# Setup order, shared copies and the last tile of a two-branch sequence kernel

## The edit

Loads are reordered and the wait for small tensors is split in two. In the setup, Wq's transposes come ahead of xT, the projections and squares for the first norms come between the weight jobs, and the factors' transpose comes before seven of the eight p products instead of at the end (on bank MI). VectorE makes both parts of four of the eight splits and copies the first four heads of p. In the last tile, scores are issued ahead of the attend of the tile before, whose turn goes to the PJ banks; a reciprocal on VectorE moves behind the softmax; the output is made and stored in two parts, three tiles and then one. The loop's order for all other tiles stays.

```diff
@@ -256,6 +258,12 @@
         def xT_bank(s):
             return BK[0] if s > 0 else MI
+        def turn_banks(g):
+
+            if g == NSEQ * NT - 2:
+                return [PJ[0][:, :], PJ[1][:, :]]
+            return [SC[:, 0:BANK], SC[:, BANK:2 * BANK]]
+
         def v_jobs(s, j):
             if j > 0:
@@ -273,11 +281,13 @@
-        SPLIT_JOBS = (1, 2, 3, 4, 5, 6, 9, 10)
+        SPLIT_JOBS = (0, 1, 3, 4, 5, 6, 9, 10)
+        ACT_HI = (0, 1, 9, 10)
+        SMALL_JOB = 2
         SETUP = [BK[0][:, :], BK[1][:, :], SC[:, 0:BANK], SC[:, BANK:2 * BANK]]
         def split_dst(n, hi):
-            cols = {1: 0, 2: BANK, 3: HW, 4: HW + BANK, 9: 2 * HW, 10: 2 * HW + BANK}
+            cols = {0: 0, 1: BANK, 3: HW, 4: HW + BANK, 9: 2 * HW, 10: 2 * HW + BANK}
             if n in cols:
                 t, c = (w_hi if hi else w_lo), cols[n]
             else:
@@ -288,12 +298,12 @@
         @block.sync
         def _(sp):
             sp.dma_start(xs[0][:, :, :], x[0].rearrange("(j p) d -> p j d", p=P)).then_inc(x_in[0], 16)
-            sp.dma_start(wg_in[:, :], Wg).then_inc(small_loaded, 16)
+            sp.dma_start(wq_in, Wq.rearrange("(h e) c -> e h c", h=H)).then_inc(wq_loaded, 16)
+            sp.dma_start(wg_in[:, :], Wg).then_inc(ffn_loaded, 16)
             for n, w in enumerate((Wr, Wkf, Wvf)):
-                sp.dma_start(ffn_in[:, n, :], w).then_inc(small_loaded, 16)
+                sp.dma_start(ffn_in[:, n, :], w).then_inc(ffn_loaded, 16)
+            sp.dma_start(wk_in, Wk.rearrange("(h e) c -> e h c", h=H)).then_inc(wk_loaded, 16)
             sp.dma_start(bg_all[:, :], bg.partition_broadcast(P)).then_inc(small_loaded, 16)
-            sp.dma_start(wq_in, Wq.rearrange("(h e) c -> e h c", h=H)).then_inc(wq_loaded, 16)
-            sp.dma_start(wk_in, Wk.rearrange("(h e) c -> e h c", h=H)).then_inc(wk_loaded, 16)
             sp.dma_start(gain_all[:, :], gain.partition_broadcast(P)).then_inc(small_loaded, 16)
             sp.dma_start(mu[:, 0:1], mu_r.rearrange("(p o) -> p o", o=1)).then_inc(small_loaded, 16)
             sp.dma_start(mu[:, 1:2], mu_k.rearrange("(p o) -> p o", o=1)).then_inc(small_loaded, 16)
@@ -326,15 +336,20 @@
                         spread_factors((j + 1) % 2, s * NT + j + 2)
             sequences(run)
+            last_out = out[NSEQ - 1].rearrange("(j p) d -> p j d", p=P)
             sp.wait_ge(y_ready, NSEQ)
-            sp.dma_start(out[NSEQ - 1].rearrange("(j p) d -> p j d", p=P), y[:, :, :]).then_inc(y_out, 16)
-            sp.wait_ge(y_out, 16 * NSEQ)
+            sp.dma_start(last_out[:, 0:NT - 1, :], y[:, 0:NT - 1, :]).then_inc(y_out, 16)
+            sp.wait_ge(y_ready, NSEQ + 1)
+            sp.dma_start(last_out[:, NT - 1, :], y[:, NT - 1, :]).then_inc(y_out, 16)
+            sp.wait_ge(y_out, 16 * (NSEQ + 1))
         V_BEFORE_EXP = (0, 1, 3)
         DVE_MASKS = (1, 2, 3)
         PE_MASKS = tuple(j for j in range(NT) if j not in DVE_MASKS)
-        NSMALL = 16 * 8
+        NSMALL = 16 * 4
+        NFFN = 16 * 4
         GAINED = (5, 6)
+        HEAD_P = 4 + HB
         @block.tensor
@@ -343,14 +358,14 @@
             def setup_job(n):
                 need(pe, setup_read, n - 3)
                 pb = SETUP[n % 4]
-                if n == 0:
+                if n == SMALL_JOB:
                     for i in range(3):
...
                 elif n < 5:
-                    w = (wq_in, wk_in)[(n - 1) // 2]
+                    w, half = (wq_in, n) if n < SMALL_JOB else (wk_in, n - 3)
                     for i in range(HB):
-                        last = pe.transpose(pb[:, i * D:(i + 1) * D], w[:, (n - 1) % 2 * HB + i, :], ident[:, :])
+                        last = pe.transpose(pb[:, i * D:(i + 1) * D], w[:, half * HB + i, :], ident[:, :])
                 elif n < 7:
                     for i in range(HB):
                         h = (n - 5) * HB + i
@@ -389,6 +404,8 @@
             def r_stage(s):
                 pe.wait_ge(xrk_ready, s + 1)
                 pe.wait_ge(decay_ready, s + 1)
+                if s == 0:
+                    pe.wait_ge(factorsT_ready, 1)
                 for j in range(NT):
                     last = pe.matmul(MI[:, j * D:(j + 1) * D], xr[:, j * P:(j + 1) * P], small_wT[:, 0:D],
                                      start=True, stop=True)
@@ -437,9 +454,10 @@
             def turn(b, g):
                 pe.wait_ge(att_a_ready, g + 1)
                 pe.wait_ge(att_b_ready, g + 1)
+                banks = turn_banks(g)
                 for half in range(2):
-                    for h in range(half * HB, (half + 1) * HB):
-                        last = pe.transpose(SC[:, h * P:(h + 1) * P], att[b][:, h, :], ident[:, :])
+                    for i in range(HB):
+                        last = pe.transpose(banks[half][:, i * P:(i + 1) * P], att[b][:, half * HB + i, :], ident[:, :])
                     last.then_inc(attT_filled, 1)
             def attend(s, par, j):
@@ -480,38 +498,40 @@
             pe.wait_ge(ident_ready, 2)
+            pe.wait_ge(wq_loaded, 16)
+            setup_job(0)
+            setup_job(1)
             xT_stage(0, 0)
-            pe.wait_ge(small_loaded, NSMALL)
-            setup_job(0)
-            pe.wait_ge(wq_loaded, 16)
-            setup_job(1)
-            setup_job(2)
+            pe.wait_ge(ffn_loaded, NFFN)
+            setup_job(SMALL_JOB)
             pe.wait_ge(wk_loaded, 16)
-            pe.wait_ge(setup_read, 1)
-            z_stage(0, 0)
             setup_job(3)
             setup_job(4)
+            pe.wait_ge(xlo_ready, 1)
+            pe.wait_ge(setup_read, 2)
+            project(0, 0, 0, (0, 1))
+            pe.wait_ge(setup_read, SMALL_JOB + 1)
+            z_stage(0, 0)
+            setup_job(5)
+            setup_job(6)
+            pe.wait_ge(setup_read, 5)
+            project(0, 0, 2, (2, 3))
             pe.wait_ge(consts_ready, 1)
             gate_stage(0)
-            setup_job(5)
-            setup_job(6)
-            pe.wait_ge(xlo_ready, 1)
-            pe.wait_ge(setup_read, 5)
-            project(0, 0, 0, range(4))
             pe.wait_ge(wo_loaded, 16)
...
             pe.wait_ge(wv_loaded, 16)
-            pe.wait_ge(setup_read, 7)
-            p_stage(0, 0, (0, 1), 4)
             setup_job(9)
-            p_stage(0, 0, (2, 3), 6)
             setup_job(10)
-            p_stage(0, 0, range(HB, H), 8)
+            p_stage(0, 0, (0,), 4)
+            pe.wait_ge(rms_ready, 1)
+            pe.wait_ge(decay_ready, 1)
+            pe.transpose(MI[0:NR, 0:P], rms[0][:, :], ident[:, :]).then_inc(factorsT_filled, 1)
+            p_stage(0, 0, range(1, H), 5)
             pe.wait_ge(setup_read, 11)
             project(0, 0, H + 4, (4, 5))
             pe.wait_ge(masks_ready, 4)
-            factorsT_stage(0, 1)
             def run(s, par, last_s):
                 for j in range(NT):
@@ -525,13 +545,15 @@
                     if nxt:
                         project(np_, nj, job(s, j, 1), (1,))
+                    if not nxt:
+                        pe.wait_ge(proj_read, v_jobs(s, j))
                     if g > 0:
...
                         project(np_, nj, job(s, j, 2), (2,))
-                    if j > 0:
+                    if j > 0 and nxt:
                         attend(s, par, j - 1)
-                    elif s > 0:
+                    elif j == 0 and s > 0:
                         attend(s - 1, 1 - par, NT - 1)
                     if j == 1:
                         v_stage(s)
@@ -553,6 +575,8 @@
                                              stop=(j not in PE_MASKS or h % HB == HB - 1))
                         last.then_inc(scores_filled, 1)
+                    if not nxt:
+                        attend(s, par, j - 1)
                     makes_p = j >= 2 and not last_s
                     if j == 0:
                         r_stage(s)
@@ -585,6 +609,7 @@
             sequences(run)
             turn(1, NSEQ * NT - 1)
+            pe.wait_ge(sg_ready, NSEQ)
             attend(NSEQ - 1, 1, NT - 1)
@@ -592,12 +617,7 @@
         def _(act):
             def setup_hi_stage(n):
                 act.wait_ge(setup_filled, n + 1)
-                if n in GAINED:
-                    act.wait_ge(small_loaded, NSMALL)
-                    act.activation(split_dst(n, True), SETUP[n % 4], ACT.Copy, scale=gain_all[:, 0:1])\
-                        .then_inc(setup_hi, 1)
-                else:
-                    act.activation(split_dst(n, True), SETUP[n % 4], ACT.Copy).then_inc(setup_hi, 1)
+                act.activation(split_dst(n, True), SETUP[n % 4], ACT.Copy).then_inc(setup_hi, 1)
             def norm_stage(s):
                 act.wait_ge(var_ready, s + 1)
@@ -675,10 +695,10 @@
                     act.wait_ge(proj_filled, first_job + i + 1)
                     act.activation(p_raw[par][:, h, :], PJ[h % 2][:, :], ACT.Copy).then_inc(proj_read, 1)
-            def squares(b, first_job, k):
+            def squares(b, first_job, k, dst=squared):
```

(86 more changed lines are left out.)

## What the kernel has to compute

```python
xn = layernorm(x)
q, k, v = (xn @ W.T per head for W in (Wq, Wk, Wv)); g = sigmoid(xn @ Wg.T + bg)
q = rms_norm(q) * qk_gain; k = rms_norm(k)
# in each chunk of 64
y_in = softmax(mask(q @ k.T / sqrt(128))) @ v
kv = k.T @ v; gamma = prod(g over the chunk)
# over the chunks
yc = q @ state; state = state * gamma + kv
s = (y_in + yc) @ Wo.T
xr, xk = mixes of xn and xn shifted by one position (mu_r, mu_k)
f = sigmoid(xr @ Wr.T) * (relu(xk @ Wk.T)**2 @ Wv.T)
x = x + s * silu(f)
```

## Baseline

| | before |
|---|---|
| median of 3 runs | 980.67 us (980.35 to 983.02) |
| the profiled execution | 983.5 us, its span 981.7 us |
| TensorE matmul busy | 921.4 us, 94% |
| VectorE / ScalarE / GpSimd busy | 866.2 / 745.7 / 602.1 us |
| chain that ended last | PE 54%, DVE 26%, ACT 10%, issue 3%, DMA 3% |
| matmul of attend (L454), mean | 280 ns |

### Its profile

The page is one execution under the profiler, slowest core; times in us unless marked ns, Lnnn a source line. Parts: engine busy times, 40 slices in busy tenths (PEclk is TensorE's granted clock), DMA queues, the critical chain, the costliest instruction groups (busy, mean ns, idle before and its releaser), DMA issues.

```text
span 981.7 us, 17942 instructions
## 1 busy us (share of the span) xinstructions
PE 921.4 (94%) x5820; PEld 781.4 (80%) x5820; DVE 866.2 (88%) x1368; ACT 745.7 (76%) x3113; POOL 602.1 (61%) x511
## 2 busy tenths in 40 slices
PE   5899999999999999999999999999999999999995
PEld 4688887887878888887887887788787887888785
DVE  4399898988989899898989989899998989989895
ACT  5787878778787887878788787877878788787761
POOL 1275674856567485675757567485665757567482
PEclk9999999999999999999999999999999999999997
DMA  4132222223132132222213222132313213212220
GB/s 115 44 108 87 77 87 97 66 87 119 45 119 87 50 115 87 82 82 108 91 51 120 79 84 87 45 119 87 119 44 109 98 44 120 86 66 87 87 101 19
DMA packets 40988, 83.67 MB, mean 85 GB/s; under 512 B 3512, under 2 KB 32576, under 8 KB 32704
## 3 DMA queue, kind: packets, MB, share of 16 engines
q1 hardware_dynamic: 40896, 82.53, 23.5%
HBM read 77.80 MB, written 4.72 MB: 84 GB/s over the span
## 4 chain that ended last, share of the span: by engine, by line
PE 54%; DVE 26%; ACT 10%; issue 3%; DMA 3%; POOL 2%; SPq 1%; POOLq 0%; ACTq 0%; DVEq 0%
PE PJ L412 24%; PE OUT L454 9%; PE SC L551 6%; PE OUT L462 6%; DVE r_sig L851 5%; PE SC L442 5%; ACT vp L695 3%; DVE p_q L935 3%; POOL att L1109 2%; DVE total L983 2%; DVE own L976 2%; ACT xn L611 2%; ACT wqk_in L681 2%; DVE woT L891 2%; DMA factors<-factors_hbm 2%
## 5 line engine op out<-in xcount | busy, mean ns | idle before, releaser
L681 ACT ACTIVATE wqk_in<-PJ 128x128 f32<-128x128 f32 x1024 | 271.2, 297 | 13.0 <-PE PJ L412 11.2
L681 ACT ACTIVATION_READ_ACCUMULATOR wqk_in<-PJ 128x1 f32 x1024 | 232.2, 229 | 0.0
L1109 POOL TENSOR_TENSOR att<-own,inv_total 64x512 f32<-64x512 f32 x64 | 94.9, 1483 | 187.9 <-DVE inv_total L985 187.9
L412 PE MATMUL PJ<-w_hi,xT_hi 128*128 128x512 f32 x384 | 180.7, 471 | 14.0 <-ACT vp L695 12.7
L412 PE MATMUL PJ<-w_lo,xT_hi 128*128 128x512 f32 x384 | 151.9, 396 | 0.0
L412 PE MATMUL PJ<-w_hi,xT_lo 128*128 128x512 f32 x384 | 151.8, 395 | 0.0
L935 DVE TENSOR_TENSOR p_q<-p_raw,factors 128x512 f32<-128x512 f32 x128 | 127.8, 1038 | 23.6 <-DMA factors<-factors_hbm 23.3
L1076 POOL TENSOR_TENSOR wo_in<-p_q,q_decay 128x512 f32<-128x512 f32 x96 | 126.8, 1340 | 34.3 <-DVE p_q L935 34.3
L1087 POOL TENSOR_TENSOR v_lo<-wv_in,v_hi 128x512 fp32r<-128x512 f32 x96 | 124.4, 1315 | 19.2 <-ACT v_hi L633 19.2
L551 PEld LDWEIGHTS SC<-xT,p_q 128*128 128x128 f32 x1024 | 124.5, 192 | 9.9 <-DVE p_q L935 3.8
L454 PEld LDWEIGHTS OUT<-vp,attT 128*128 128x128 f32 x1024 | 126.9, 196 | 6.3 <-issue 0.8
(11 more groups left out here) (144 smaller groups left out, 1941.1 us busy)
## 6 DMA issues: line engine op xcount, KB each, us to landing
factors<-factors_hbm SPq DMA_DIRECT2D x64, 1024.0 KB, 4.5
xs<-in_x SPq DMA_DIRECT2D x16, 256.0 KB, 5.0
y<-in_x SPq DMA_DIRECT2D x16, 256.0 KB, 2.7
out<-y SPq DMA_DIRECT2D x16, 256.0 KB, 2.3
factors_hbm<-factorsT SPq DMA_DIRECT2D x64, 8.0 KB, 1.3
wqk_in<-in_Wq SPq DMA_DIRECT2D x1, 512.0 KB, 4.6
wqk_in<-in_Wk SPq DMA_DIRECT2D x1, 512.0 KB, 5.7
wo_in<-in_Wo SPq DMA_DIRECT2D x1, 512.0 KB, 4.4
```

Of the source, the lines that this page charges most:

```text
L412: last = pe.matmul(pb[:, :], lhsT, rhs, start=(i == 0), stop=(i == len(hi_lo_pairs) - 1))
L681: last = act.activation(squared[:, k * HB + i, :], PJ[k % 2][:, i * D:(i + 1) * D], ACT.Square, accum_out=ssq[b][:, k * HB + i:k * HB + i ...
L1109: pool.tensor_tensor(att[b][CH:P, :, CH:P], own[b][CH:P, :, :], inv_total[b][CH:P, :].rearrange("p (h o) -> p h o", o=1) .broadcast_to([CH ...
```

## Timing with the edit

The kernel now needs 1.2% less time.

With the change the kernel takes 971.74 us (median, 970.74 to 973.08) against 981.85 us (980.35 to 984.75) for the kernel before, measured beside it. The ratio on record is 0.9883 with a 95% interval of 0.9865 to 0.9902, about 11.5 us; the quotient of the two medians is 0.9897, 10.1 us, and lies in the same interval. The profiled executions have spans of 981.7 us before and 969.6 us after, 12.1 us apart, and the two traces can be laid over each other: GpSimd writes part of att once in every tile (L1109 before, L1147 after), so the starts of these 64 writes show where the shift arises.

A forecast was written before the change was run, and what follows sets the result against it. The prediction took the head's chain to run through the factors, and the tail's last scores to wait behind attend. It summed 980.67 - 5 (head) - 4 (tail) = 971.5 us, range 968.0 to 975.5.

The forecast's parts named there:

- 5 us in the head: Head, before the loop: the earlier p_q and ScalarE's vanished wait together gain 5 us, between 3 and 7.
- 4 us in the tail: Last tile and output: earlier scores, divided output and a higher clock together gain 4 us, between 3 and 6.5.
- The first factors' round trip: Head: factors' norms ready at 27.56, transposed copy only at 36.58, p_q waits until 42.93; about 10 us, not fully obtainable.
- ScalarE ends its v copies only about 1 us earlier: Head: ScalarE's v copies were to end only about 1 us earlier than 36.68.
- start near 36: Head: p_q, behind all eight p copies and the mixing, was to start about 36, 7 us earlier.
- placed near 32: Head: the factors' landing was estimated near 32 us, from the same durations in the new order.
- ScalarE's 4.18 us of waiting: Head: ScalarE's 4.18 us wait on the statistics of the next sequence was to go.
- The shift is carried to the end: Loop: tile after tile was to carry the head's 5 us to the end, the loop being unchanged.
- softmax's last part forward by 2.3 us: Tail: with scores ahead of attend, the softmax was to start its last part 2.3 us earlier.
- The last output costs 0.9 us less: Tail: two output operations after the last matmul were to fall from 0.69 us each to about a quarter, 0.9 us.
- the new wait costs (0.2 us): Tail: waiting for the first part's product was to cost about 0.2 us, a smaller last store saving about that.
- the clock gives 1 us: Tail, last attend: a shorter idle stretch before it might keep the clock above 0.50, counted as 1 us.

## Afterwards

### Why the prediction was right

The forecast was 971.5 us, from 5 us in the head and 4 us in the tail; 971.74 us was measured, a ratio of 0.9883 (0.9865 to 0.9902). The direction, the two places and the range were right; that the figure was met within 0.3 us is luck. The forecast's sum, 980.67 - 5 - 4, is 971.67 and was put down as 971.5; it takes 9 us off, where the gain was 10.1 us by the medians and 11.5 by the ratio, and the kernel before, measured beside it, took 981.85 us and not 980.67. The cause of the gain is that two stretches outside the loop were shortened: the trace after is 6.5 us ahead when the first tile's softmax is done and gains 4.3 us behind the last tile but one (another 1 us between them belongs to the execution before). With the tail put back alone the kernel took 975.02 us (0.9921), so the head makes about two thirds.

1. *The first factors' round trip (transpose, store, load) bounds the head, and moving their transpose up frees it.* Right. Before, VectorE waited 10.24 us for the load; after, no wait for it is left. With that move alone, in the kernel before, the ratio was 0.9962 (and 0.9949 in a second run). The stretch from ScalarE's v copies to GpSimd's first write of att (the attention weights) then took 12.69 and 12.70 us, for 16.50 before and 12.66 with the whole change. With the whole change but the transpose late it took 17.43 us. The move is worth 3.8 us.

2. *ScalarE ends its v copies only about 1 us earlier, so the head gives 5 us.* This term was mis-sized. The copies started 2.7 us earlier (32.70 for 35.39), and the head gave 3.8 + 2.7 = 6.5 us. The forecast gave no sum for this 1 us; where it said how it placed the new order, it took the durations of the trace before, and there TensorE's matmuls ran slowly: the products for a_hi had a median of 422 ns, with the change 275 ns, and 421 ns is also what a matmul of that form took in the last attend at a granted clock of 0.50, the level of 1.2 GHz. In the kernel before TensorE began at 7.58 us, was idle for 1.70 us ahead of 10.37, and for 1.11 us ahead of 17.79; the short durations, those of the loop, began at 21.6. With the change it began at 5.85 us with the transposes of Wq, had no wait over 0.32 us up to the first projection, and the short durations began at 12.0. The Trainium skill, on the page "TensorE: Matmul & The Clock Gate", section "What's actually happening", says that "the default state is throttled, and activity releases the throttle"; the 422 and 275 ns agree with it. With the early transpose and 52 idle transposes in TensorE's gaps, and no job, split or copy moved, the v copies started at 32.24 us and the first write of att came at 44.95, as with the whole change (45.36). By the times that filled kernel was only 1.0 us faster than the early transpose alone (977.58 for 978.59 us), and 2.6 us slower than the whole new head with the old tail (975.02 us). So TensorE's rate makes all of the 2.7 us in one pair of traces, its share in the mean is not settled, and the new job order and the shared splits stay possible for the rest. The sharing of the p copies has no share: with all eight on ScalarE again the first p copy to the v copies took 7.36 us, for 7.61.

3. *p_q (p times the factors) would wait for all p copies and the mixing, and start near 36.* The wait was named rightly: p_q now follows the mix, which VectorE had waited 4.61 us for. It starts at 34.16, and its two operations take 2.98 us instead of 1.30, beside GpSimd's product of v, which takes 2.68 us for 2.04. The factors, placed near 32, came earlier: their load was issued at 25.30, and with the page's median of 4.6 us to landing that is near 30, an estimate. ScalarE's 4.18 us of waiting on the next sequence's statistics went, as forecast.

4. *The shift is carried to the end.* Right. It was 6.53 us at tile 0 and 6.73 at tile 36. A step of 1.0 us at tile 37 is a round trip of the factors that came late in the execution before, and no effect of the change.

5. *Scores ahead of attend bring the softmax's last part forward by 2.3 us.* It came 2.56 us sooner after the write of att in the tile before. The low clock, which had covered the attend (0.57 from 960 to 964 us), now covers the turn ahead of the scores and half of the scores (0.57 from 950 to 954). Where it falls is a matter of the execution: with the output in one piece this turn and these scores ran at 1.00, and the same stretch took 1.31 us less.

6. *The last output costs 0.9 us less, the store saves as much as the new wait costs (0.2 us), the clock gives 1 us.* These parts were sized wrongly, and that they nearly balance is luck. The two operations fell to 0.29 us each, for 0.69, and not to a quarter: 0.64 us from the first start to the store's issue, for 1.44; from that issue to the end it takes 1.98 us, for 2.69. Together that is 1.5 us, and with the output in one piece the end came 4.14 us after the last matmul, for 2.66. The clock held through the last turn (1.07 us for 1.94), but the attend then waited 0.92 us for VectorE's first product and fell to 0.50 all the same, so turn and attend together took 5.38 us for 5.62. The tail is 2.56 + 0.24 + 1.51 = 4.3 us in this pair of traces. In the six traces with the old tail the stretch from the write of att in the last tile but one (tile 62) to the end took 22.53 to 25.69 us, and with the new tail 20.45 and, in the run with all p copies on ScalarE, 19.92 us. In the shortest of the six the attend before the last scores took 2.02 us and in the longest 3.75, so one pair does not size the tail; by the ratios it is worth 3.7 us (0.9921 for 0.9883).

### What to carry to other kernels

In a stage that runs once, look for the round trip whose input is ready early and that is started late by program order; moving its start is worth what the wait behind it shows, until the next producer takes over. Before durations of TensorE in a setup are added up, compare the same form of matmul there and in the loop: with 422 ns for 275, starting TensorE earlier can be worth as much as a shorter chain. And when the parts of a change are each near the scatter of the times, one operation that every tile repeats, laid over in two traces, tells in which tile each microsecond arose. A second execution of the same kernel then has to tell which of them belong to the change: here one at tile 37 did not, and an unchanged tail varied by 3 us.

### What the runs showed of the hardware that was not expected

- The granted clock column read 1.00 from 14 to 22 us in the kernel before, while matmuls took the 422 ns that belong to 0.50. In these traces' setup the column does not show the low level and the durations do. With 52 idle transposes in TensorE's gaps, the 24 of them at the start took 421 ns at first and 272 at the end, the column at 1.00 throughout. With 34 of them the column read 0.50 from 18 to 20 us, and there a 128x512 matmul inside a group took 0.63 us, for 0.39 to 0.40 at 1.00 from 22 us on.
- Two executions of one head (the whole change, and the same with its output in one piece) differed by 1.41 us at the first tile, since the short matmul durations began near 12.0 us in one and after 14.1 in the other.
- Filling TensorE's gaps helps only as far as they are filled: with 34 idle transposes, after 2.60 us of waiting, the granted clock stood at 0.69 over the next four microseconds, and with 18 more transposes in that gap it stood at 1.00 over the same four (16 to 20 us).
- The load of the factors, 4.5 us in the median to landing, came late now and then: in one execution of before it released p_q 5.72 us after issue, and with the transpose put back late p_q of the last tile waited 2.52 us for it and started 7.45 us after its issue.
- VectorE's p_q and GpSimd's product, both 128x512 in float32, ran slower side by side: 2.98 us for 1.30 and 2.68 for 2.04 (two operations each). Over the 64 tiles of the kernel before, p_q took 1.28 to 1.30 us at 19 tiles where that product did not run beside it, and 1.46 to 3.00 at the 45 where it did.
